# A graph layer on one core: the group sums of each third step at another place in the queues of TensorE, ScalarE and VectorE

**Profiler page.** The page is one execution under the profiler, slowest core; times in us unless marked ns, Lnnn a source line. Parts: engine busy times, 40 slices in busy tenths (PEclk is TensorE's granted clock), DMA queues, the critical chain, the costliest instruction groups (busy, mean ns, idle before and its releaser), DMA issues.

```text
span 1032.3 us, 13786 instructions
## 1 busy us (share of the span) xinstructions
PE 920.9 (89%) x4807; PEld 599.8 (58%) x4807; DVE 440.3 (43%) x903; ACT 192.6 (19%) x327; POOL 746.2 (72%) x789
## 2 busy tenths in 40 slices
PE   3488989899897989989898998989899898989997
PEld 1155756576465656657565665756566565656665
DVE  5243534344343444435343443535344343534533
ACT  2221212111111111112121111212111111211211
POOL 6777777777777777777777777777777777777540
PEclk9589999999998999989999998999999999999999
DMA  8867878877877787778777778778877877787640
GB/s 306 302 195 239 243 229 240 240 228 231 240 238 231 237 242 228 231 239 240 230 239 240 230 230 239 239 231 240 239 232 231 239 239 230 240 238 233 211 123 19
DMA packets 80845, 236.68 MB, mean 229 GB/s; under 512 B 14793, under 2 KB 16591, under 8 KB 80825
## 3 DMA queue, kind: packets, MB, share of 16 engines
q0 software_dynamic: 62560, 205.05, 67.9%
q1 hardware_dynamic: 17844, 31.30, 8.4%
q10 hardware_dynamic: 420, 0.11, 0.1%
HBM read 223.59 MB, written 12.80 MB: 229 GB/s over the span
## 4 chain that ended last, share of the span: by engine, by line
POOL 50%; PE 26%; issue 17%; DMA 4%; DVE 1%; ACT 1%; ACTq 0%; POOLq 0%
POOL raw L359 50%; PE y L1046 8%; PE hp L1029 8%; PE acc L980 6%; DMA raw<-in_x_dram,idx_all 4%; PE acc L992 2%; PE turned L1015 2%; DVE rstT_lo L629 1%; PE turned L1005 1%; ACT rstT_hi L442 1%; PE y L1165 0%; PE hp L1165 0%; DMA idx_first<-in_src_dram 0%; POOL raw L365 0%; DVE rst L623 0%
## 5 line engine op out<-in xcount | busy, mean ns | idle before, releaser
L359 POOL DMA_INDIRECT raw<-in_x_dram,idx_all x780 | 743.4, 953 | 245.1 <-issue 231.7
L980 PE MATMUL acc<-raw,onehot 128*32 128x512 f32 x1564 | 203.2, 635 | 82.1 <-DMA raw<-in_x_dram,idx_all 79.4
L1029 PE MATMUL hp<-w_hi,rstT_hi 128*128 128x512 f32 (+1 forms) x392 | 160.8, 410 | 8.3 <-DVE rstT_lo L629 6.6
L1046 PE MATMUL y<-w_hi,hT_hi 128*128 128x512 f32 x384 | 165.6, 431 | 0.0
L1029 PE MATMUL hp<-w_hi,rstT_lo 128*128 128x512 f32 (+1 forms) x392 | 161.5, 412 | 0.0
L612 DVE TENSOR_TENSOR sums_lo<-acc,sums_hi 128x512 fp32r<-128x512 f32 x66 | 45.6, 691 | 265.2 <-ACT sums_hi L435 265.2
L980 PEld LDWEIGHTS acc<-raw,onehot 128*32 128x32 f32 x1564 | 41.0, 112 | 201.2 <-DMA raw<-in_x_dram,idx_all 117.4
L1046 PE MATMUL y<-w_hi,hT_lo 128*128 128x512 f32 x384 | 157.2, 409 | 0.0
L1046 PE MATMUL y<-w_lo,hT_hi 128*128 128x512 f32 x384 | 156.6, 408 | 0.0
L1029 PE MATMUL hp<-w_lo,rstT_hi 128*128 128x512 f32 (+1 forms) x392 | 155.2, 396 | 0.0
L652 DVE SCALAR_TENSOR_TENSOR hT_lo<-turned,hT_hi 128x512 fp32r<-128x512 f32 (+1 forms) x98 | 67.6, 690 | 119.6 <-ACT hT_hi L449 119.5
(11 more groups left out here) (107 smaller groups left out, 619.9 us busy)
## 6 DMA issues: line engine op xcount, KB each, us to landing
raw<-in_x_dram,idx_all POOLq DMA_INDIRECT x780, 3.8
xt<-in_x_dram SPq DMA_DIRECT2D x48, 256.0 KB
out_dram<-z SPq DMA_DIRECT2D x48, 256.0 KB, 3.8
stage<-in_L_gnn_W_dram SPq DMA_DIRECT2D x6, 512.0 KB, 11.4
hb<-in_L_gnn_W_dram SPq DMA_DIRECT2D x1, 512.0 KB, 6.1
z<-in_L_gnn_W_dram SPq DMA_DIRECT2D x1, 512.0 KB, 7.0
b1b<-in_L_gnn_b_dram SPq DMA_DIRECT2D x1, 512.0 KB, 11.1
stage<-in_dst_dram SPq DMA_DIRECT2D x1, 387.0 KB
```

The costliest lines, as they stand in the source:

```text
L359: pool.indirect_dma_start(out=raw[:, at, b, :], out_offset=None, in_=table[:, :], in_offset=bass.IndirectOffsetOnAxis(ap=idx_all[:, s:s + ...
L980: mm = pe.matmul(acc[b * QN:(b + 1) * QN, :], onehot[:, i, k, :], raw[:, at, b, :], start=(j == 0), stop=(j == max(n for n in range(DEEP) ...
L1029: mm = pe.matmul(hp[h][0:n, :], rstT[b][:, c, 0:n], w1[a][:, c, h * D:(h + 1) * D], start=(c == 0 and a + b == 0), stop=(c == TC - 1 and a ...
L1046: mm = pe.matmul(y[0:n, :], hT[a][:, j, 0:n], w2[b][:, j, :], start=(j == 0 and a + b == 0), stop=(j == HC - 1 and a == 1))
```

**Starting point.**

| | before |
|---|---|
| median of 3 runs | 1032.21 us (1029.78 to 1032.98) |
| the profiled execution's own time | 1034.26 us |
| its span | 1032.3 us |
| mean granted clock of TensorE | 0.956 |
| PE busy | 920.9 us (89%) |
| POOL busy | 746.2 us (72%) |
| VectorE, ScalarE busy | 440.3 us (43%), 192.6 us (19%) |
| gathers (L359, x780) | 743.4 us busy, 953 ns each; 245.1 us idle before them, 231.7 of it "issue" |
| PE sums (L980) | 203.2 us busy; 82.1 us idle before them, 79.4 of it for gathers |

**Computes.**

```python
# x: 6250 x 512 float32; src, dst: 100000 int32, sorted by dst; W1: 512 x 1024; W2: 1024 x 512
neigh = segment_sum(x[src], dst, num_segments=6250)
rst = (1.0 + eps[0]) * x + neigh
h = maximum(rst @ W1 + b1, 0.0)
h = h @ W2 + b2
y = x + (h + x)
out = (y - mean(y)) / sqrt(var(y) + 1e-5)      # over the 512 columns
```

**Modification.** No operation is added or taken away; three queues are reordered. In `step_2` the sums of group 4m+4 go behind the second hidden transpose and eight products of the second layer, where they stood ahead of both; ScalarE's and VectorE's copies follow. `rst_T` of that step has five products behind it, not six. In the last steps (m = 15) group 63 is summed in the first layer of tile 46 and not behind it, group 64 behind eight and not twelve products, and group 65 behind two and not twelve products of tile 47; behind the last `rst_T` of tiles 46 and 47 now stand five and ten products of the second layer, where none stood.

```diff
@@ -483,8 +483,8 @@
                 root(T - 1, 0)
                 normalise(T - 1, 0)
                 h_hi(T, 0)
+                h_hi(T, 1)
                 sums_hi(4 * m + 4, 0, 3 * m + 1)
-                h_hi(T, 1)
                 rst_hi(T + 1)
 
             with nc.allow_non_contiguous_dma(reason="an edge a partition"):
@@ -532,9 +532,9 @@
 
             T = 3 * m + 1
             root(T - 1, 0)
+            sums_hi(4 * m + 3, 3, 3 * m + 1)
             normalise(T - 1, 0)
             h_hi(T, 0)
-            sums_hi(4 * m + 3, 3, 3 * m + 1)
             h_hi(T, 1)
             sums_hi(4 * m + 4, 0, 3 * m + 1)
             rst_hi(T + 1)
@@ -543,8 +543,8 @@
             root(T - 1, 1)
             normalise(T - 1, 1)
             h_hi(T, 0)
+            sums_hi(4 * m + 5, 1, 3 * m + 2)
             h_hi(T, 1)
-            sums_hi(4 * m + 5, 1, 3 * m + 2)
             rst_hi(T + 1)
 
             T = TILES - 1
@@ -717,10 +717,10 @@
                 scale_shift(T - 1, 0)
                 h_lo(T, 0)
                 add_bias(T, 1)
-                sums_lo(4 * m + 4, 0)
                 h_lo(T, 1)
                 select(T + 2, 0, groups_of(m + 1, 0))
                 one_hots(4 * m + 5, 1)
+                sums_lo(4 * m + 4, 0)
                 make_rst(T + 1, 2, m)
                 rst_lo(T + 1)
                 double_x(T + 1, 2)
@@ -876,11 +876,11 @@
             T = 3 * m + 1
             residuals(T - 1, 0, m)
             take_moments(T - 1, 0)
+            sums_lo(4 * m + 3, 3)
+            scale_shift(T - 1, 0)
             add_bias(T, 0)
-            scale_shift(T - 1, 0)
             h_lo(T, 0)
             add_bias(T, 1)
-            sums_lo(4 * m + 3, 3)
             h_lo(T, 1)
             select(T + 2, 0, groups_of(m + 1, 0))
             sums_lo(4 * m + 4, 0)
@@ -895,8 +895,8 @@
             scale_shift(T - 1, 1)
             h_lo(T, 0)
             add_bias(T, 1)
+            sums_lo(4 * m + 5, 1)
             h_lo(T, 1)
-            sums_lo(4 * m + 5, 1)
             make_rst(T + 1, 0, m + 1)
             rst_lo(T + 1)
             double_x(T + 1, 0)
@@ -1089,13 +1089,15 @@
                 take(one, 16)
                 hidden_T(T, 0)
                 take(one, 8)
+                take(two, 4)
+                hidden_T(T, 1)
+                take(two, 4)
                 quads(4 * m + 4, 0, 0, 2 * m + 2)
-                hidden_T(T, 1)
-                take(two, 12)
+                take(two, 6)
                 level2(T + 1, 2, groups_of(m, 2))
-                take(two, 6)
+                take(two, 5)
                 rst_T(T + 1)
-                take(two, 6)
+                take(two, 5)
 
             pe.wait_ge(s_go, 1)
             quads(0, 0, 0, 0)
@@ -1128,30 +1130,34 @@
 
             T = 3 * m + 1
             one, two = layer1(T), layer2(T)
-            take(one, 16)
+            take(one, 4)
+            quads(4 * m + 3, 3, 1, 2 * m + 1)
+            take(one, 12)
             hidden_T(T, 0)
             take(one, 8)
-            quads(4 * m + 3, 3, 1, 2 * m + 1)
+            take(two, 4)
             hidden_T(T, 1)
-            take(two, 12)
+            take(two, 4)
             quads(PART, 0, 0, PART // 2)
-            take(two, 12)
+            take(two, 6)
             level2(T + 1, 2, groups_of(m, 2))
+            take(two, 5)
             rst_T(T + 1)
+            take(two, 5)
 
             T = 3 * m + 2
             one, two = layer1(T), layer2(T)
             take(one, 16)
             hidden_T(T, 0)
             take(one, 8)
-            take(two, 4)
+            take(two, 2)
+            quads(PART + 1, 1, 1, PART // 2)
             hidden_T(T, 1)
-            take(two, 8)
-            quads(PART + 1, 1, 1, PART // 2)
             take(two, 6)
             level2(T + 1, 0, groups_of(m + 1, 0))
             take(two, 6)
             rst_T(T + 1)
+            take(two, 10)
 
             def layer2_by_columns(T, chunks):
                 n = rows_of(T)
```

**Forecast.** Gathers were taken to set the pace until the last gather-bound wait. Gains of 0.7 + 1.7 + 1.6 + 1.2 = 5.2, less 0.2 of stalls, gave 5.0 us: 1027.2 us, between 1024.2 and 1030.2.

**Effect.** New time over old: 0.9957, so close to no change.

| | before | after |
|---|---|---|
| median | 1032.21 us (7 runs, 1029.78 to 1033.38) | 1027.40 us (7 runs, 1026.35 to 1029.02) |
| ratio | | 0.9957 (95% interval 0.9944 to 0.9970) |
| the profiled execution's own time | 1034.26 us | 1029.02 us |
| its span | 1032.3 us | 1027.0 us |
| mean granted clock of TensorE | 0.956 | 0.970 |

What follows compares the result with a forecast made beforehand.

Steps and rivals of the forecast that it cites:

- What bounds the kernel: In the loop: gathers set the pace until about 970 us; work moved there brings nothing until the last gather-bound wait.
- Where the limit goes: Third step: 2.3 us less work behind group 60's landing at 928.3 us; group 61's landing at 943.4 leaves 1.6 us.
- The lower rate: Behind group 61's wait, grown to some 3 us: TensorE may slow, 1.0 us later instead of 1.6 earlier; 0.7 us taken.
- Tile 46: Five products behind its last transpose fill most of idle 0.84 and 1.41 us: 1.7 us; 16 products behind, 1.6 to 1.8.
- Tile 47: Ten products behind its last transpose fill the idle 1.25 us; 1.2 us gained in the sum.
- The small stalls: Taken off the summed gain of 5.2 us: 0.2 us of small stalls.
- The other side: TensorE slows after group 61's wait and again in the last steps, giving back 1.0 and 2.6 us more: 1033.5 us.
- the first term: Third step's part of the sum, around the waits for groups 60 and 61: 0.7 us gained.

**Why the prediction was right, and where its terms were off.**

The main cause of the 4.8 us lies in the last two whole tiles, around their last input transpose. There VectorE prepares the rows for the transpose, and ScalarE and VectorE copy the transposed rows, while TensorE had nothing left to do. The change puts products there: three idle times of 0.84, 1.41 and 1.25 us shrank to one of 0.24, and the first 16 products of tile 47, which had run in part at the lower rate, took 4.00 us where they took 5.53. With these products moved back ahead at both places, and every sum still at its new place, the kernel took 1034.35 us beside 1033.96 us of the kernel before: the gain is all in this. With the last steps' change alone, the third step as before, it took 1028.91 us: all of the gain is there.

- **What bounds the kernel.** The prediction said that the gathers set the pace and that work moved inside the loop brings nothing until the last gather-bound wait. That held: with the third step's change alone the ratio was 1.0006 (0.9993 to 1.0019), and TensorE's idle time for gathers was 77.3 us in the changed kernel, before 79.4 us.
- **Where the limit goes.** It said that the 2.3 us moved ahead of group 60's landing would be cut to 1.6 us by the landing of group 61 at 943.4 us. The trace has that landing end the wait at 943.12 us, and group 61 done 1.77 us earlier. The 0.3 us of stalls that it expected around the transpose are there (0.33 us), and the wait covers them.
- **The lower rate: the mis-sized term.** It allowed for a fall of the clock behind that grown wait, which would turn 1.6 us gained into 1.0 us lost, and took 0.7 us as a mean of both outcomes; that is the mean only if the better one comes about two times in three, and no reason was given for such odds. In the profile of the change the wait was 3.27 us, the rest of the tile's first layer took 5.02 us where it took 3.41, and 0.17 us were left. Of the five profiles with this wait (all with the new third step) four turned slow behind it, with waits of 1.96, 2.43, 3.27 and 3.56 us, and one stayed at full rate, with a wait of 2.17 us; that one kept 1.6 us. Over the ten runs of the third step's change alone the gain is not told from nothing (at most 0.7 us). So the term measures 0.17 us in the pair of profiles, and four of five profiles had the worse outcome. The price of a fall was too high as well: each of the four cost 1.6 us, so it took back what was gained and no more. The 2.6 us taken were read off the fall in the kernel before, where by the trace sums, transpose and 12 products lost 2.8 us (7.10 us where they take 4.30 at the full rate). The Trainium skill (TensorE: Matmul & The Clock Gate, Part 1) states that the K of the clock gate's trace events is 4 or 8, never 5, 6 or 7. The trace agrees: the mean granted clock of 0.66 from 944.2 to 949.2 us in the changed kernel is 3.4 us at 0.50 and the rest at full clock. The page also states that one kernel measures 6, 11 or 14 slow matmuls at its start from run to run; what the runs here show of such a difference is the mean granted clock, 0.962 to 0.981 over the ten executions with the third step's change alone.
- **Tile 46.** It gave 1.7 us of filled idle time and 1.6 us for the products behind it. Measured between the two traces: 1.94 us and 1.53 us. With only this tile's products moved back ahead, the idle 0.84 and 1.41 us returned and the 16 products took 5.55 us, 3.5 us in the trace.
- **Tile 47.** It gave 1.2 us; the traces have 1.47 us, and 0.25 us more in the tile behind it (3.70 us for 16 products, not 3.95). With only this tile's products moved back ahead it was 1.4 us. The term was a little small: the idle time was sized rightly (1.25 us), but products that follow an idle engine also start slower, which it left out.
- **The small stalls.** 0.2 us in the last steps were set against the gain. One is there: 0.24 us ahead of tile 47 at 992.53 us.
- **The other side.** Its strongest case against itself was a fall behind the wait for group 61 and one more in the last steps, ending at 1033.5 us; its own terms (1.0 and 2.6 us lost, 1.7 and 1.2 gained, 0.2 of stalls) add up to 1033.1. The first fall came, but cheaper; the second did not come in any kernel that has tile 46's products behind its transpose.

The sum was 5.0 us; the medians differ by 4.8 us and the two spans by 5.3. It is that near in part by luck, because two misses offset each other: in the two profiles the first term brought 0.5 us less than taken (0.17, not 0.7), and the last two tiles 0.9 us more (1.94 + 1.53 + 1.47 + 0.25 = 5.2 us against 1.7 + 1.6 + 1.2 - 0.2 = 4.3).

**What to carry to other kernels.**

Where another engine sets the pace, moving work ahead of a wait only moves the wait; look for gains behind the last such wait, here in the steps written out after the loop, and fill there the time that the copies behind a transpose take. Count an idle time in such a place with the rate of what follows it, and measure both between points that the change leaves alone: here one tile's start to the end of the span (58.4 us against 53.3) was steady within 0.2 us in every kernel with the same last steps, while whole runs of one kernel differed by up to 6 us.

**What the runs showed of the hardware.**

The length of a wait did not tell whether TensorE's clock falls behind it. A wait of 1.96 us was followed by slow products, one of 2.69 us (for group 62, with the sums of group 61 later) and one of 2.17 us were not. The waits for gathers inside the loop say the same: in the kernel before one of 3.55 us, ending at 266.8 us, was followed by a granted clock of 1.00 (267 to 272 us), and in the changed kernel one of 1.90 us, ending at 342.4 us, by one of 0.66 (342 to 347 us). Two idle times of 0.84 and 1.41 us ahead of tile 47, with only four transposes between them, were followed by the fall (a mean granted clock of 0.69 to 0.70) in all four profiles that have them: 16 products in 5.53 to 5.55 us where they take 4.00. A single idle time of 1.25 us, ahead of tile 48, was not, in all four profiles that have it (3.94 to 3.96 us for 16 products, at a granted clock of 1.00). Timeline of PE with tile 47's ten products ahead of its last transpose, the short wait of 1.96 us:

```profile
942.05 1.84 PE L980 MATMUL acc<-raw,onehot 128*32 128x512 f32 x8 [1.96 <-DMA raw<-in_x_dram,idx_all]
943.82 0.80 PE L1029 MATMUL hp<-w_hi,rstT_hi 128*128 128x512 f32 x1
944.41 0.63 PE L1029 MATMUL hp<-w_hi,rstT_lo 128*128 128x512 f32 x1
944.84 0.63 PE L1029 MATMUL hp<-w_lo,rstT_hi 128*128 128x512 f32 x1
```

The 8 matmuls of the sums took 1.84 us there and 1.06 us at the full clock. What decides between the two outcomes stays open.
